# New issue orders for all engines in a decoder layer: three on-chip subtractions of GpSimd placed elsewhere, w_down's transform in one piece

**Profiler page.** One profiled execution on the slowest core, in us unless ns is written; L12 is line 12 of the kernel. 1 busy time (PEld: TensorE's weight loads), 2 busy tenths in 40 slices (PEclk: granted clock), 3 DMA queues, 4 the chain that ended last, 5 costly groups with the idle time before them and its releaser, 6 DMA issues.

```text
span 130.2 us, 2071 instructions
## 1 busy us (share of the span) xinstructions
PE 121.5 (93%) x706; PEld 103.1 (79%) x706; DVE 84.6 (65%) x201; ACT 75.3 (58%) x152; POOL 68.8 (53%) x89
## 2 busy tenths in 40 slices
PE   5999999999999749999999995999999999999991
PEld 2368999999999727788888882888988888888890
DVE  1499978979999999796969882483625222330151
ACT  1999896729966672529499799860122437541000
POOL 2223999992989770996029269804000409694000
PEclk9999999999999995999999999999999999999999
DMA  3999927000000000000000000000121000000031
GB/s 116 337 398 410 362 60 305 0 3 5 3 0 0 0 3 0 5 0 0 0 0 0 8 0 0 0 0 0 40 81 43 2 0 0 3 0 0 0 121 40
DMA packets 3822, 7.63 MB, mean 59 GB/s; under 512 B 544, under 2 KB 1952, under 8 KB 3684
## 3 DMA queue, kind: packets, MB, share of 16 engines
q1 hardware_dynamic: 3806, 7.50, 15.9%
q10 hardware_dynamic: 6, 0.01, 0.0%
HBM read 6.46 MB, written 1.05 MB: 58 GB/s over the span
## 4 chain that ended last, share of the span: by engine, by line
PE 36%; DVE 24%; POOL 15%; ACT 11%; issue 9%; DMA 2%; DVEq 0%; POOLq 0%; ACTq 0%
PE bank L1206 17%; PE bank L1211 10%; PE bank L1215 5%; POOL wug L330 4%; DVE st L698 3%; ACT L562 3%; POOL wd_b L324 3%; DVE xh_home L881 3%; ACT back L562 2%; DMA x_res<-in_x_first 2%; DVE bank L826 2%; PE bank L1220 2%; POOL wd_a L324 2%; POOL x3T L335 2%; POOL x_res L311 2%
## 5 line engine op out<-in xcount | busy, mean ns | idle before, releaser
L1206 PE MATMUL bank<-xh_home,wug 128*128 128x512 f32 x192 | 44.1, 390 | 0.0
L1206 PEld LDWEIGHTS bank<-xh_home,wug 128*128 128x128 f32 x192 | 35.9, 188 | 7.5
L341 POOL TENSOR_TENSOR hs<-back,hs 128x256 fp32r<-128x256 f32 x16 | 11.9, 746 | 24.1 <-ACT hs L574 24.0
L905 DVE SCALAR_TENSOR_TENSOR back<-bank,sc_up,back 128x512 f32<-128x512 f32 x16 | 12.0, 747 | 17.7 <-PE bank L1206 15.6
L562 ACT ACTIVATE back<-bank,vecs 128x512 f32<-128x512 f32 x16 | 10.9, 689 | 13.5 <-PE bank L1206 13.3
L1109 PE MATMUL bank<-watt,xT 128*128 128x256 f32 x96 | 14.0, 288 | 0.1
L270 POOL TENSOR_SCALAR veps<-mv 128x2 f32<-128x2 f32 x12 | 2.9, 241 | 20.2 <-DVE mv L701 19.9
L1109 PEld LDWEIGHTS bank<-watt,xT 128*128 128x128 f32 x96 | 12.4, 189 | 0.4 <-DVE xT L740 0.3
L341 POOL TENSOR_TENSOR hs_odd<-back,hs_odd 128x256 fp32r<-128x256 f32 x16 | 12.0, 752 | 0.0
L698 DVE BATCH_NORM_STATS2 st<-x_res 128x6 f32<-128x256 f32 x24 | 9.0, 415 | 2.6 <-DMA x_res<-in_x_first 2.5
L324 POOL TENSOR_TENSOR wd_b<-wd_a 128x1024 f32<-128x1024 f32 x4 | 10.5, 2636 | 0.0
(11 more groups left out here) (122 smaller groups left out, 249.2 us busy)
## 6 DMA issues: line engine op xcount, KB each, us to landing
wd_a<-in_w_d SPq DMA_DIRECT2D x1, 1024.0 KB, 8.2
front<-in_w_ug SPq DMA_DIRECT2D x2, 512.0 KB, 9.2
back<-in_w_ug SPq DMA_DIRECT2D x2, 512.0 KB, 3.8
out<-x_res SPq DMA_DIRECT2D x8, 128.0 KB, 1.9
wd_b<-in_w_qkv SPq DMA_DIRECT2D x3, 256.0 KB, 4.3
x_res<-in_x SPq DMA_DIRECT2D x1, 512.0 KB, 6.3
x_res<-in_x_first SPq DMA_DIRECT2D x1, 385.0 KB, 3.1
back<-in_ctx_t SPq DMA_DIRECT2D x1, 260.0 KB
```

The costliest lines, as they stand in the source:

```text
L341: g.tensor_tensor(hs_of[i][:, 1, n % JB, :], sg[:, n % RING, i, :], hs_of[i][:, 0, n % JB, :].bitcast(F32), ALU.subtract).then_inc(s["h_lo ...
L905: v.scalar_tensor_tensor(both, B("GG", n, 1)[:, :], sc_up[:, j:j + 1], both, ALU.mult, ALU.mult)\
L1206: ins = mm(dst[:, :].rearrange("p (b s) -> p b s", s=SEQ), wug[:, wa, k, at_col + j * P:at_col + (j + 1) * P], xh_home[:, 2 * q:2 * q + 2, ...
```

**Timings so far.**

| | us |
|---|---|
| time, median of 3 runs | 134.31 (133.57 to 134.62) |
| the profiled execution's own time | 133.37 |
| its span | 130.2 |
| TensorE busy (706 products) | 121.5, 93% |
| VectorE / ScalarE / GpSimd busy | 84.6 / 75.3 / 68.8 |
| granted clock, mean | 0.987 |

**Task.**

```python
# x: 4 batches x 256 tokens x 256; ctx: 4 x 256 x 64; INTER = 1024; float32 throughout
h = layernorm(x)
q, k, v = elu(h @ q_w.T + q_b) + 1, elu(h @ k_w.T + k_b) + 1, h @ v_w.T + v_b      # 16 heads of 16
x = x + ((q @ (k.T @ v)) / (q @ sum(k) + 1e-6)) @ o_w.T + o_b                      # linear attention
p = softmax(where(mask, -inf, (ctx @ Wq.T + bq) @ (ctx @ Wk.T + bk).T / 8 * layernorm(x)))
x = x + p                                                                          # 256 x 256 per batch
h = fwht(layernorm(x) * SU_ug) / 64                                                # Hadamard transform, 256
h = silu(h @ W_gate.T * (ws_gate * 64)) * (h @ W_up.T * (ws_up * 64))
x = x + (fwht(h * SU_dp) / 64) @ W_down.T * (Wscale_dp * 64)                       # Hadamard transform, 1024
```

**Patch.** Only the orders of issue differ: ORDER, and the sequences of GpSimd, ScalarE and VectorE. No operation is added, dropped, resized or given to another engine. On GpSimd x3_lo(1) comes ahead of ug_lo(1), and add_ob(3) between ug_lo(1) and ug_lo(2). WD 0 to 3 stand together before XH(1), OUT(3) and the gate products, with their wd_scale, wd_hi and wd_lo ahead of hidden(0) and silu(0). T3(2) stands before GG(7), and normalise(3, 2) before h_hi(3). The hunk that swaps GpSimd's first two memsets is left out here.

```diff
--- before.py
+++ after.py
@@ -56,13 +56,13 @@
 ORDER = (
     ("J", 8), ("mx", 0), ("J", 1), ("J", 5), ("u", 0), ("T1", 0), ("u", 1), ("SC", 0), ("K", 0), ("V", 0), ("T1", 1),
     ("Q", 0), ("ST", 0), ("K", 1), ("NUM", 0), ("V", 1), ("T1", 2), ("AT", 0), ("Q", 1), ("OUT", 0), ("ST", 1),
-    ("V", 2), ("NUM", 1), ("SC", 2), ("K", 2), ("AT", 1), ("Q", 2), ("T1", 3), ("OUT", 1), ("V", 3), ("SC", 1),
-    ("T3", 0), ("ST", 2), ("K", 3), ("NUM", 2), ("SC", 3), ("Q", 3), ("AT", 2), ("ST", 3), ("NUM", 3), ("T3", 1),
-    ("WD", 0), ("XH", 0), ("AT", 3), ("OUT", 2), ("WD", 1), ("XH", 1), ("WD", 2), ("OUT", 3), ("GG", 0), ("GG", 1),
-    ("GG", 2), ("GG", 3), ("GG", 4), ("WD", 3), ("GG", 5), ("GG", 6), ("GG", 7), ("T3", 2), ("H", 0), ("T3", 3),
-    ("L", 0), ("H", 1), ("XH", 2), ("H", 2), ("L", 1), ("E", 0), ("H", 3), ("XH", 3), ("L", 2), ("E", 1), ("E", 2),
+    ("V", 2), ("NUM", 1), ("K", 2), ("T1", 3), ("AT", 1), ("SC", 2), ("Q", 2), ("OUT", 1), ("SC", 1), ("ST", 2),
+    ("V", 3), ("T3", 0), ("NUM", 2), ("K", 3), ("Q", 3), ("SC", 3), ("AT", 2), ("ST", 3), ("NUM", 3), ("T3", 1),
+    ("XH", 0), ("OUT", 2), ("AT", 3), ("WD", 0), ("WD", 1), ("WD", 2), ("WD", 3), ("XH", 1), ("OUT", 3), ("GG", 0),
+    ("GG", 1), ("GG", 2), ("GG", 3), ("GG", 4), ("GG", 5), ("GG", 6), ("T3", 2), ("GG", 7), ("H", 0), ("H", 1),
+    ("XH", 2), ("T3", 3), ("H", 2), ("L", 0), ("L", 1), ("E", 0), ("L", 2), ("E", 1), ("XH", 3), ("E", 2), ("H", 3),
     ("L", 3), ("E", 3), ("GG", 8), ("GG", 9), ("GG", 10), ("GG", 11), ("GG", 12), ("GG", 13), ("GG", 14), ("GG", 15),
-    ("H", 4), ("H", 5), ("L", 4), ("H", 6), ("L", 5), ("E", 4), ("E", 5), ("L", 6), ("E", 6), ("F", 7),
+    ("H", 4), ("H", 5), ("H", 6), ("L", 4), ("E", 4), ("L", 5), ("L", 6), ("E", 5), ("E", 6), ("F", 7),
 )
 
 
@@ -350,43 +350,43 @@
             shift_of(1, 1)
             rstd_of(1, 2)
             butterfly(0, 0)
+            add_ob(0)
             shift_of(1, 2)
-            add_ob(0)
             rstd_of(1, 3)
             mask_sum()
+            shift_of(1, 3)
+            add_ob(1)
             butterfly(0, 1)
-            add_ob(1)
-            shift_of(1, 3)
+            rstd_of(2, 0)
             butterfly(1, 0)
-            rstd_of(2, 0)
             ug_lo(0)
+            butterfly(1, 1)
             rstd_of(3, 0)
-            scale_up()
             shift_of(3, 0)
-            butterfly(1, 1)
             rstd_of(2, 1)
             butterfly(2, 0)
+            butterfly(2, 1)
             add_ob(2)
-            butterfly(2, 1)
             rstd_of(3, 1)
+            scale_up()
             shift_of(3, 1)
+            x3_lo(1)
             ug_lo(1)
-            x3_lo(1)
+            add_ob(3)
             ug_lo(2)
             ug_lo(3)
-            add_ob(3)
             rstd_of(2, 2)
-            rstd_of(2, 3)
             h_lo(0)
             rstd_of(3, 2)
+            shift_of(3, 2)
+            rstd_of(2, 3)
             h_lo(1)
-            rstd_of(3, 3)
             h_lo(2)
             h_lo(3)
-            shift_of(3, 2)
-            shift_of(3, 3)
+            rstd_of(3, 3)
             h_lo(4)
             h_lo(5)
+            shift_of(3, 3)
             h_lo(6)
             h_lo(7)
             h_lo(8)
@@ -576,104 +576,104 @@
             table(ACT.Silu, 0)
             mx_copy()
             w_hi('wk', 0)
+            one_rows()
             bias_hi(K_COLS)
-            ctx_hi(0)
-            one_rows()
+            u_copy()
             u_hi(0)
-            u_copy()
+            w_hi('wv', 1)
             xT_hi(0)
-            w_hi('wv', 1)
             w_hi('wq', 2)
             negate_mean(1, 1)
             bias_hi(Q_COLS)
+            normalise(1, 1, xn)
             exp_k(0)
-            normalise(1, 1, xn)
-            hadamards()
+            u_hi(1)
+            negate_mean(1, 2)
+            ctx_hi(0)
             xT_hi(1)
-            negate_mean(1, 2)
+            wo_hi()
+            exp_q(0)
+            negate_mean(1, 3)
+            ug_hi(0)
+            normalise(1, 2, xn)
             ctx_hi(1)
-            u_hi(1)
-            exp_q(0)
-            normalise(1, 2, xn)
-            negate_sug()
-            wo_hi()
             exp_k(1)
-            ug_hi(0)
-            negate_mean(1, 3)
             xT_hi(2)
             at_hi(0)
-            ug_hi(1)
             exp_q(1)
             mask_bias()
+            ug_hi(1)
+            normalise(1, 3, xn)
             prob(0)
-            normalise(1, 3, xn)
             at_hi(1)
+            xT_hi(3)
             exp_k(2)
+            exp_q(2)
+            negate_sug()
+            negate_mean(3, 0)
             score_evac(2)
-            negate_mean(3, 0)
-            exp_q(2)
-            xT_hi(3)
             normalise(3, 0, xn3)
+            mix_in(0)
+            prob(1)
             ug_hi(2)
-            table(ACT.Exp, 1)
-            mix_in(0)
-            ug_hi(3)
-            prob(1)
             x3_hi(0)
             exp_k(3)
-            score_evac(3)
             exp_q(3)
-            at_hi(2)
+            hadamards()
             pre_hi(0)
             negate_mean(3, 1)
+            at_hi(2)
+            pre_hi(1)
             normalise(3, 1, xn3)
-            pre_hi(1)
+            score_evac(3)
             mix_in(1)
+            xh_hi(0)
             x3_hi(1)
-            wd_hi(0)
-            xh_hi(0)
             at_hi(3)
             xh_hi(1)
+            wd_hi(0)
+            table(ACT.Exp, 1)
+            ug_hi(3)
             wd_hi(1)
+            wd_hi(2)
+            wd_hi(3)
             silu(0)
-            wd_hi(2)
-            prob(2)
             silu(1)
             silu(2)
+            prob(2)
             h_hi(0)
-            h_hi(1)
             silu(3)
             silu(4)
+            negate_mean(3, 2)
+            h_hi(1)
+            h_hi(2)
+            normalise(3, 2, xn3)
             prob(3)
-            h_hi(2)
+            h_hi(3)
             silu(5)
-            h_hi(3)
-            wd_hi(3)
-            negate_mean(3, 2)
+            mix_in(2)
+            silu(6)
             h_hi(4)
+            h_hi(5)
+            h_hi(6)
+            x3_hi(2)
             negate_mean(3, 3)
-            silu(6)
-            h_hi(5)
-            normalise(3, 2, xn3)
-            h_hi(6)
-            mix_in(2)
             normalise(3, 3, xn3)
+            mix_in(3)
             silu(7)
-            x3_hi(2)
-            mix_in(3)
+            h_hi(7)
+            xh_hi(2)
             x3_hi(3)
-            xh_hi(2)
-            h_hi(7)
             xh_hi(3)
             silu(8)
             silu(9)
             silu(10)
             h_hi(8)
+            h_hi(9)
             silu(11)
             silu(12)
-            h_hi(9)
+            silu(13)
             h_hi(10)
-            silu(13)
             h_hi(11)
             silu(14)
             h_hi(12)
@@ -916,29 +916,29 @@
             v.memset(bias_raw, 0.0).then_inc(s['bias_zero'], 1)
             ln_stats(1, 0)
             normalise1(0)
-            bias_lo(0, K_COLS)
             w_lo(0)
             ln_stats(1, 1)
+            bias_lo(0, K_COLS)
             xT_lo(0)
             u_lo(0)
             w_lo(1)
             bias_lo(1, Q_COLS)
             w_lo(2)
             ln_stats(1, 2)
+            elu_k(0)
+            v_add(0)
+            u_lo(1)
+            xT_lo(1)
+            elu_q(0)
+            diagonal(0)
+            ln_stats(1, 3)
             ctx_lo(0)
-            elu_k(0)
-            ln_stats(1, 3)
-            v_add(0)
-            xT_lo(1)
-            u_lo(1)
-            diagonal(0)
-            elu_q(0)
+            wo_lo()
+            attend(0)
             ctx_lo(1)
-            attend(0)
-            wo_lo()
             elu_k(1)
+            xT_lo(2)
             at_lo(0)
-            xT_lo(2)
             v_add(1)
             elu_q(1)
             add_attn(0)
@@ -947,74 +947,74 @@
             times_score(0)
             logits(0)
             attend(1)
+            v_add(2)
             softmax(0)
-            v_add(2)
             ln_stats(3, 0)
             at_lo(1)
+            xT_lo(3)
             elu_k(2)
             elu_q(2)
-            xT_lo(3)
             add_attn(1)
             ln_stats(2, 1)
-            v_add(3)
+            diagonal(2)
             times_score(1)
             logits(1)
-            diagonal(2)
+            v_add(3)
             mix_out(0)
             softmax(1)
-            x3_lo(0)
+            ln_stats(3, 1)
             attend(2)
             elu_k(3)
-            ln_stats(3, 1)
+            x3_lo(0)
             elu_q(3)
             diagonal(3)
+            pre_lo(0)
             at_lo(2)
-            pre_lo(0)
             attend(3)
             mix_out(1)
+            pre_lo(1)
+            xh_lo(0)
+            add_attn(2)
             wd_scale(0)
-            pre_lo(1)
+            at_lo(3)
+            xh_lo(1)
             wd_lo(0)
-            at_lo(3)
-            xh_lo(0)
-            xh_lo(1)
-            add_attn(2)
```

(28 more changed lines are left out.)

**After the run.** The edit saved 4.2% of the run time.

The changed kernel takes 128.56 us (median of 4 runs, 128.08 to 129.16) against 134.34 us (also of 4 runs; 134.31 over the first 3): ratio 0.958, interval 0.952 to 0.964. The forecast was 131.1 us in a range of 129.3 to 134.0. The profiled execution took 128.67 us with a span of 126.9 us; before it was 133.37 and 130.2 us.

A forecast was written before the change was run, and what follows sets the result against it. The prediction took TensorE to bound the kernel, so only idle and lower-clock time could be won: 134.3 - 2.0 (w_down's residual) - 1.3 (normalised tile), rounded to 131.1 us, with a range of 129.3 to 134.0 us.

The forecast's parts named there:

- What bounds the kernel: Whole kernel: TensorE, busy 121.5 of 130.2 us, sets the time; only its idle time and lower-clock stretches can be won.
- The collision of w_down's residual with GpSimd: First hole, 46 to 52 us: VectorE's residual runs alone, gate products start about 54.5 us against 56.5; 2.0 us survive.
- the half-clock products: Products behind w_down's delayed transform: some 1.2 us of slow products, counted with 1.8 us of wait as 3.0 us.
- The wait for the normalised tile: Second hole: TensorE waits 1.62 us for batch 2's tile; placing it ahead of h_hi(3) was counted as 1.3 us.
- The sum: Whole kernel: 134.3 - 2.0 - 1.3, rounded to 131.1 us.
- before 46 us there is almost nothing to win: Early part of the kernel: TensorE is busy 9.90 of the 10 us from 30 us on, at full clock.
- The strongest way to the other side: First Silu about 60 us, not 58.7: gate products run out of banks, clock falls, 136 us; slower by over 1%: 0.10.

**Why the prediction was wrong.**

**What bounds the kernel: right.** It was said that TensorE sets the time, so that only its idle and half-clock stretches could be won. After the change TensorE is busy 120.3 of 126.9 us and the granted clock is 1.00 throughout (0.987 before).

**The collision of w_down's residual with GpSimd: right, but worth 1.5 us at the end in place of 2.0.** It was said that VectorE's residual of 3.41 us beside GpSimd's of 2.36 would fall to 1.22 us, that the half-clock products behind it would go, and that the gate products would start at about 54.5 us in place of 56.5: 2.0 us. They start at 54.68 against 56.52 us, 1.84 us earlier. In the changed kernel with the two GpSimd operations put back in the old order, the residual took 3.23 us and the median span rose from 126.8 to 128.3 us. The same swap alone in the kernel before gave nothing (ratio 0.998): the gate products started 1.3 us earlier, and TensorE then waited for other engines. So the gain reached the end only beside the other new orders, a condition that the prediction did not state. The half clock went as said: two 128x512 transform products that took 1.22 us at a stage clock of 0.73 are now part of four in 1.18 us at 1.00.

The traces show a lock and no sharing of bandwidth. VectorE's residual ended 1.09 us after GpSimd's operation did, about its full duration alone (1.22 us), and GpSimd's operation took 2.35 us, no longer than alone (2.41). The Trainium skill, page "SBUF — State Buffer", section "SBUF: two separate sides", says of the port pair which VectorE and GpSimd share that whichever operation "starts first gets the pair for the whole instruction; the other fully blocks", for VectorE operations with two SBUF inputs beside a GpSimd operation that reads SBUF. The traces agree, in both directions: 0.04 us ahead, VectorE took 0.68 us and GpSimd 2.90 in place of 2.39; 0.21 us behind, VectorE took 2.72. A VectorE operation with one input in PSUM took its usual 0.68 us while the butterfly ran.

**The wait for the normalised tile: the size came out by luck.** It was said that placing T3(2), TensorE's transpose of batch 2's third norm, ahead of the last gate product gives 1.3 us. The pair of traces gives 3.28 - 1.84 = 1.44 us between the gate products of batches 0 and 1 and those of batches 2 and 3. But that move alone gave 1.0 us (132.31 us, ratio 0.993), and with the two collisions gone as well the time came down only to 131.42 us. An earlier start of the gate products was given back until w_down's last pieces were done before the first Silu and ScalarE reached the norm of batch 2 ahead of the second softmax with its table load of 1.28 us. With w_down's pieces together and GpSimd's add_ob(3) early, the norm started at 75.4 us and TensorE waited 1.8 us for it. With ScalarE's order of that stretch as well, this wait was gone and the down products started at 77.20 us, as in the changed kernel; yet from the first gate product to the first of batches 2 and 3 TensorE still took 37.98 us, no less than before (37.59), where the changed kernel takes 36.15. So the 1.44 us of the pair came together with the order of the down products and what goes with it on the other engines, for which the prediction had no term.

**The sum: this is the step that failed.** It was said that before 46 us there is almost nothing to win, from one trace, and the sum was "134.3 - 2.0 - 1.3" (131.0 us, put down as 131.1). The 3.3 us is what this pair of traces gives, 130.2 - 126.9. But it was taken off a median time whose executions are not like the profiled one, and others had more to win before 46 us. In the profiled execution VectorE's residual of w_o, at 20 us, started 0.04 us ahead of GpSimd's butterfly, and TensorE was busy for 9.86 of the 10 us from 20 us on. In an execution in which that residual started 0.24 us behind and took 2.70 us it was busy for 9.19 us. With that butterfly placed behind the add of 1.1 us alone, the spans came out at 129.9 to 130.8 us beside 130.9 to 132.6, and the time fell by 1.2 us. So the sum lacked a term of 1.2 us: a second collision of the two engines, which the change also removes (w_o's residual now starts at 19.01 us, 4.5 us ahead of the butterfly). The one trace shows no wait there, only the tie of 0.04 us, and I did not look for ties.

The profiled execution was also quick at its opening: TensorE's first K product came at 9.09 us, where other executions with the same opening orders had it between 8.94 and 10.26 us. In 57 runs of the kernel before the median span was 131.4 us, 1.2 us more than the profiled one; how much of that is the tie and how much the opening was not measured.

**The main cause of the outcome.** The new orders take two collisions of VectorE with GpSimd apart, w_o's residual at 20 us and w_down's at 45 us, and keep TensorE supplied between the first Silu and the gate products of batches 2 and 3. From 131.4 to 126.8 us, the median spans differ by 4.6 us. The collisions account for 1.2 us (w_o's residual) and 1.5 us (w_down's residual), each measured with one swap, the first in the kernel before and the second in the changed one (there between two chips). That leaves 1.9 us, by subtraction, for the orders behind the first Silu. Nearly all of it lies behind the first down product: the kernel with both collisions apart, the early norm, w_down's pieces together and ScalarE's order from the first Silu on had spans of 128.6 us, 1.8 over the changed kernel, though it reached the first down product as early; from there to the gate products of batches 2 and 3 TensorE was idle for 1.43 us against 0.42. No run changed that last stretch alone, so its cause is read and not shown. The times differ by 5.8 us, 1.2 more than the spans. The kernel before took 134.34 us on its first chip and 133.07 to 133.68 us on the others, which may be most of it; the kernel after ran on one chip only, so this stays open.

**The strongest way to the other side.** It was said that the first Silu, at 60 us, would leave the gate products without banks. ScalarE's first Silu table load did move from 58.76 to 60.29 us, but no gate product waited for a bank. With add_ob(3) early and w_down's pieces not moved, it did happen: TensorE waited 1.8 us for w_down's residual, the granted clock from 65 to 80 us was 0.90, and the time was back at 132.79 us, as in the kernel before (ratio 1.000), though far from 136.

**What to carry to other kernels.**

Where VectorE subtracts or adds two on-chip tiles while GpSimd runs, look for starts within some tenths of a microsecond of each other: in these traces VectorE, 0.03 to 0.24 us behind, paid about 2.0 to 2.2 us beside operations of 2.4 us, and a tie in the trace is a coin that the next execution may toss the other way. Before taking a gain off a median, hold the profiled execution's span against those of other executions. A wait taken out early was worth something here only where every engine between there and the end also got its work earlier; add the moves up one by one before crediting any.

**What was not expected of the hardware.**

- The same VectorE operation took 0.68 us when it started 0.04 us ahead of GpSimd's, and 2.72 us when it started 0.21 us behind.
- The kernel before spread over 129.7 to 132.6 us in span; the kernel with w_o's collision taken apart over 0.9 us, and the changed kernel over 1.1 us.
- TensorE's first K product came anywhere from 8.94 to 10.26 us in nine executions with the same opening orders.
- The time lay 1.75 to 1.97 us over the span in 44 of 57 executions and up to 3.4 us in the others. What the rest is was not found.
